# A fused attention and RWKV kernel on one core: in the first group, PE's wait for derived constants stands at their first use, the constants come through ScalarE's queue, and a weight is prepared behind the second output projection

## The edit

Three edits, all on the first group or ahead of it.

1. PE no longer waits for `derived` ahead of its first step. The wait stands in `turn_p` of group 0, step 0.
2. The four small tensors are issued by ACT, ahead of its first wait, and in another order (`cols` first). SP's list has `wv` in their place, behind `wk` and ahead of the transposed `x`, `wq` and the mask.
3. `centre_value_weights` is called in `project` of group 0 behind `project.1`, and so ahead of the transposes (`turn_n`). The four copies to `wvv` are made by DVE, behind its `project.1`, and no longer by ACT ahead of the `tanh`.

```diff
             load_c(0)
             wload("wk", wk[:], ...)
-            wload("columns", consts[:], w["consts"])
-            wload("columns", headb, w["headb"])
-            wload("columns", meanb, w["meanb"])
-            wload("columns", cols[:], w["columns"])
+            wload("wv", wv[:], w["wv"].rearrange("(c p) n -> p c n", p=P))
             load_t(0)
...
             sp.dma_start(nmask[:], mg[0]).then_inc(loaded_m.sem, 16)
-            wload("wv", wv[:], w["wv"].rearrange("(c p) n -> p c n", p=P))
...
             def turn_p(g, n):
+                if first_group(g) and n == 0:
+                    pe.wait_ge(derived, 2)
...
             def project(g, b):
...
+                if first_group(g) and b == 1:
+                    pe.wait_ge(loaded_w["mixes"], W_COUNT["mixes"])
+                    centre_value_weights()
...
             def low(g, _):
                 if first_group(g):
                     pe.wait_ge(loaded_w["mixes"], W_COUNT["mixes"])
-                    centre_value_weights()
...
             pe.wait_ge(zeroed, 3)
-            pe.wait_ge(derived, 2)
...
             def low(g, _):
-                if first_group(g):
-                    for e in range(NC):
-                        act.wait_ge(turned_v, e + 1)
-                        fn(big["wvv"][:, e, :], spare[e], ACT.Copy).then_inc(centred_v, 1)
...
+            for dst, n in ((cols[:], "columns"), (consts[:], "consts"), (headb, "headb"), (meanb, "meanb")):
+                act.dma_start(dst, w[n]).then_inc(loaded_w["columns"], 16)
             act.wait_ge(zeroed, 1)
...
             def project(g, b):                                     # DVE
...
+                if first_group(g) and b == 1:
+                    for e in range(NC):
+                        dve.wait_ge(turned_v, e + 1)
+                        nc.vector.tensor_copy(big["wvv"][:, e, :], spare[e]).then_inc(centred_v, 1)
```

More of the change, by code:

```diff
@@ L605, in share, with centre_value_weights @@
                 last.then_inc(full, 1)
+            def centre_value_weights():
+                for e in range(NC):
+                    if e == 3:
+                        pe.wait_ge(centred_v, 1)
+                    for c in range(NC):
+                        last = mm(spare[e][:, c * P:(c + 1) * P], wv_rows[c // 2][:, c % 2, e * P:(e + 1) * P], centre,
+                                  start=True, stop=True)
+                    last.then_inc(turned_v, 1)
             def project(g, b):
@@ L624, in turn_n @@
                 last.then_inc(full, 1)
-            def centre_value_weights():
-                for e in range(NC):
[L629 to L634, removed]
             def low(g, _):
```

## The computation

```python
q, k, v = hidden @ Wq + bq, ctx @ Wk + bk, ctx @ Wv + bv
attn = softmax(q @ k.T / 4 + mask)
x = _norm((attn @ v) @ Wo + bo + hidden) * gamma + beta
```

```python
xn = _ln(x, ln1_w, ln1_b); sx = _token_shift(xn, state)
xxx = tanh((xn + sx * maa_x) @ maa_w1) ; xxx = matmul(xxx, maa_w2)
x5 = xn + sx * (maa_stack + xxx)             # inputs of w, k, v, r, g
w = exp(-exp(time_decay + tanh(x5[1] @ decay_w1) @ decay_w2))
r, k, v, g = x5[3] @ Wr.T, x5[0] @ Wk.T, x5[2] @ Wv.T, silu(x5[4] @ Wg.T)
s = a + w * s, out = r . (u * a + s), a = k v^T     # a scan over 128 tokens
att = groupnorm(out) * gn_w + gn_b
x = x + (att * g) @ Wo.T                     # then ln2 and the feed-forward part
```

## Baseline

| | |
|---|---|
| median of 3 runs | 2274.32 us (2273.31 to 2276.19) |
| the profiled execution | 2273.57 us |
| its span in the trace | 2271.8 us |
| PE busy | 2143.0 us, 94% |
| DVE busy | 1953.2 us, 86% |
| ACT busy | 1260.9 us, 56% |
| POOL busy | 585.4 us, 26% |
| DMA | 69.88 MB |

### Its profile

One profiled execution on the slowest core, in us unless ns is written; L12 is line 12 of the kernel. 1 busy time (PEld: TensorE's weight loads), 2 busy tenths in 40 slices (PEclk: granted clock), 3 DMA queues, 4 the chain that ended last, 5 costly groups with the idle time before them and its releaser, 6 DMA issues. The chain is left out here.

```text
span 2271.8 us, 41733 instructions
## 1 busy us (share of the span) xinstructions
PE 2143.0 (94%) x14176; PEld 1477.1 (65%) x14176; DVE 1953.2 (86%) x4863; ACT 1260.9 (56%) x4405; POOL 585.4 (26%) x700
## 2 busy tenths in 40 slices
PE   7796999999999999999999999999999999999876
PEld 4574766667676666767667676766767676676533
DVE  2277989989898998989899898989989898998982
ACT  5555383845738384573838457383845738384312
POOL 1312232142223214222331422232142223314200
PEclk7898999999999999999999999999999999999977
DMA  8001001010010101001010100101010010100000
GB/s 282 31 20 31 2 11 50 11 50 11 16 35 11 50 11 50 11 16 36 11 50 11 50 11 14 38 11 50 11 50 11 11 41 11 50 2 29 1 19 10
DMA packets 48978, 69.88 MB, mean 31 GB/s; under 512 B 20512, under 2 KB 26656, under 8 KB 48768
## 3 DMA queue, kind: packets, MB, share of 16 engines
q1 hardware_dynamic: 48768, 67.21, 9.0%
HBM read 50.42 MB, written 16.78 MB: 30 GB/s over the span
## 5 line engine op out<-in xcount | busy, mean ns | idle before, releaser
L1237 DVE TENSOR_TENSOR_SCAN st<-ws,st 128x256 f32<-128x256 f32 x1024 | 637.7, 686 | 0.1
L866 ACT ACTIVATE probs_or_mixes<-probs_or_mixes,least 128x128 f32<-128x128 f32 x1024 | 399.0, 403 | 100.1 <-DVE least L1184 99.1
L1226 DVE TENSOR_TENSOR st<-bank_pair,kT 128x1016 f32<-128x1016 f32 x256 | 308.2, 1204 | 87.9 <-PE bank_pair L721 87.9
L1247 DVE TENSOR_TENSOR st<-st,rT 128x1024 f32<-128x1024 f32 x256 | 318.1, 1243 | 0.0
L1126 POOL TENSOR_SCALAR rstd<-rstd 128x1 f32<-128x1 f32 x96 | 26.6, 277 | 1099.9 <-ACT cin L899 599.9
L1184 DVE CUSTOM_DVE_ANT_0 probs_or_mixes<-bank,nmask 128x128 f32<-128x128 f32 x1024 | 231.2, 285 | 82.4 <-PE bank L568 76.8
L1120 POOL TENSOR_TENSOR probs_or_mixes<-probs_or_mixes 128x512 f32<-128x512 f32 x160 | 190.2, 1221 | 341.2 <-DVE probs_or_mixes L1278 341.2
L866 ACT ACTIVATION_READ_ACCUMULATOR probs_or_mixes<-probs_or_mixes,least 128x1 f32 x1024 | 206.7, 202 | 0.0
L721 PE MATMUL bank_pair<-v_hi,sel 32*128 32x256 f32 x1024 | 194.1, 340 | 10.6 <-DVE st L1226 10.4
L721 PE MATMUL bank_pair<-v_lo,sel 32*128 32x256 f32 x1024 | 166.8, 286 | 0.0
L721 PEld LDWEIGHTS bank_pair<-v_hi,sel 32*128 32x128 f32 x1024 | 114.4, 185 | 72.3 <-issue 35.4
(11 more groups left out here) (150 smaller groups left out, 4214.3 us busy)
## 6 DMA issues: line engine op xcount, KB each, us to landing
inputs_turned<-in_ctx_turned SPq DMA_DIRECT2D x16, 512.0 KB, 3.5
inputs_turned<-in_x_turned SPq DMA_DIRECT2D x16, 512.0 KB, 4.4
xin<-in_x SPq DMA_DIRECT2D x16, 512.0 KB, 3.7
x<-xin SPq DMA_DIRECT2D x16, 512.0 KB, 4.1
keep<-x SPq DMA_DIRECT2D x16, 512.0 KB, 3.6
out<-keep SPq DMA_DIRECT2D x32, 256.0 KB, 2.0
nmask<-in_mask SPq DMA_DIRECT2D x16, 128.0 KB, 4.1
wo<-in_wo SPq DMA_DIRECT2D x2, 1024.0 KB, 12.4
```

The source lines that it names most:

```text
L866: last = fn(pr[:, n % 4, j, :], pr[:, n % 4, j, :], ACT.Exp, bias=least[:, n, j:j + 1], scale=-1.0, accum_out=rsum[:, n, j:j + 1])
L1226: tt(dst, src, over(kv, DU, 1), ALU.mult).then_inc(outer.sem, 1)
L1237: last = nc.vector.tensor_tensor_scan(v, ws[:, c].rearrange("p b t -> p (b t)"), v, 0.0, ALU.mult, ALU.add)
L1247: tt(v, v, over(rT[:, u // PER, :], DU, 1), ALU.mult).then_inc(weighed.sem, 1)
```

## Timing with the edit

Run time stayed within half a per cent, down by 0.15%.

| | before | after |
|---|---|---|
| median of 22 runs each, in us | 2275.32 (2271.83 to 2277.86) | 2271.12 (2268.82 to 2274.73) |
| the profiled execution | 2273.57 | 2272.42 |
| its span | 2271.8 | 2270.6 |

The ratio of after to before is 0.9985, with a 95% interval of 0.9979 to 0.9991: the changed kernel takes 3.4 us less (2.0 to 4.8), 0.15%; the two medians of the table lie 4.2 us apart. The gain is less than the 0.2% set as the bound. The measured time lies in the range of 2269.0 to 2277.3; the forecast was 2273.4, a gain of 0.95. Both the gain and the loss of which the forecast was made are in the trace.

The account below looks back on a forecast made before the run. PE, busy 94% of the span, was taken as the bound, with gains possible only where group 0 is alone. Start -2.5, norm +1.55 and 0 behind it gave -0.95 us, so 2273.4 us, range 2269.0 to 2277.3.

Parts of the forecast that it names:

- The term: Start of group 0: `query` starts when `wq` lands, at 12.5 instead of 14.98, a gain of 2.5 us.
- its bytes are only exchanged in order: Start transfers: with the DMA engines full, `wq` behind `wv` lands 0.75 us later, at 12.5 instead of 11.75.
- The lower branch: Start: `value` can fall into the low clock, taking 1.9 us more, leaving a gain of 1 to 2 us.
- at the latest: Start: DVE derives the constants off the path, at the latest from 7.57 to 9.70 us.
- The mechanism: Norm of group 0: clock falls in 7.3 us of PE idling; `low` takes 3.78, not 1.89, ending 1.55 us later.
- Zero was taken for what follows `low`: Norm from `low_rank` on: between +1.2 us if begun cold and -3.2 if the clock is back; 0 taken.
- The clock stays up through the norm: Rival, norm of group 0: `low` takes 1.89 us, sum -2.8 us, 2271.5; chance 0.10.
- The start wins next to nothing: Rival, start: second queue delays `wk`, `value` runs cold, `query` at 14.5; sum +1.0 us, 2275.4; chance 0.12.
- the clock moved: Two score-loop rivals: more full clock, -6.9 us, 2267.5, chance 0.15; less, +6.2 us, 2280.5, chance 0.08.
- the sign that the prediction named: Score loop: a clearly different share of full clock from 20 to 56 us would show the prediction wrong.

Follow-up runs that it names:

- e3: Only the third edit (products behind the second projection, copies on DVE) on the kernel before, start unchanged; ratio to before 1.0011.
- e1: Only the first edit against the kernel before: PE's wait for `derived` moved to `turn_p`, transfers in the old order; ratio to before 1.0004.
- e4: Against e2, the four small tensors go back from ACT's queue to SP's, behind `wv`; ratio to before 0.9969.
- e5: The changed kernel plus eight unread 128x256 products on PE between group 0's transposes and `low`; ratio to before 0.9971.
- e2: The changed kernel without the third edit: start edits only, products and copies of the value weight where they were before; ratio to before 0.9977.
- e10: The same kernel as e2, the start edits without the third, timed again on another chip; ratio to before 0.9969.
- e7: Start edits without the third, plus 22 unread products ahead of the transposes in groups 0 and 1 and eight before group 1's `low`; ratio to before 0.9941.
- a9_after: The changed kernel run again with no edit, on another chip; ratio to before 0.9988.
- e8_holes_and_end: e7 plus unread products in seven of PE's pauses in the last group; ratio to before 0.9922, median 2259.92 us.

## Looking back

### Why the prediction was right or wrong

**The start.** DVE's wait held `key` back, but what held `query` back was the landing of `wv`, at 13.1 us in the earlier trace rows and in e3 with the same start. In e3 `key` begins 1 us sooner (8.06), PE then waits 1.34 us for `wv`, and `query` starts at 15.04 all the same; e1 shows that the wait alone is worth nothing. It is `wv` moved ahead that lets the other edits pay. The term was mis-sized: 2.5 us were taken, because `wq` was to land at 12.5. It lands at 11.0 to 11.5 in the ten profiles with both edits, and at 12.2 with the small tensors back on SP. The step that failed is "its bytes are only exchanged in order": more bytes moved in the same time (352 GB/s in the changed kernel from 2 to 12 us, 339 in e4). That the small transfers beside large ones leave less time unused would explain it, and is not shown apart from the earlier issue of `wq` (2.80 against 4.70). The gain in `query` is then set by PE's own chain, and turns on whether `value` is warm: 3.55 us in the profile of the changed kernel, 2.45 and 2.82 in its repetitions. The lower branch, `value` at the low clock, was named in the prediction. The sentence that DVE would be done by 9.70 "at the latest" was wrong as well: `meanb` came later on ACT's queue, and DVE was done at 10.32. It cost nothing.

The Trainium skill, DMA: Bandwidth & Descriptors, section "Issuing engines are not separate DMA queues", says that a second issuer saves issue time alone. By the landing of `wq` (11.4 against 12.2) and the 369 against 318 GB/s from 6 to 8 us, the trace does not agree in this stretch of small transfers, as far as one profile of e4 tells; by the time of the whole kernel no difference is to be seen.

**The norm.** The mechanism was right: the clock fell in the hole, the transposes ran at the low clock, `low` took 3.75 us (3.78 forecast), and copies and products were hidden. Zero was taken for what follows `low`; from the end of `low` to `proj_r` it is 12.84 us before and 12.51, 12.80 and 12.83 in the three profiles of the changed kernel. e3 and e5 settle for `low` that it is the clock, and not the copies or the place of the products. What the prediction did not have is a cost far behind the norm. From the transposes of group 0 to the end of the span ("norm" and "rest" together) the three profiles of the changed kernel and e3 take 2190.3 to 2190.9 us; before, e1, e2 and e10 take 2187.8 to 2188.4. The third edit so costs about 2.2 us in e3 against before, 1.3 of them in the norm and 0.9 in the last group (see the end of this document), where 1.55 was forecast.

The Trainium skill, TensorE: Matmul & The Clock Gate, section "HAM oscillation — how this bites in real kernels", says that short bursts of matmuls between waits are each begun at the throttled clock. The traces with the third edit agree: the transposes take 1.97 us behind an idle time of 7.36, and `low` 3.75 behind one of 4.36.

**The sum.** The forecast was -0.95 and the measurement -3.4 us (-2.0 to -4.8). The two profiles that it was made for differ by -1.2 us in their spans, near the forecast, but the terms in it are not those forecast: -3.55 at `query` instead of -2.5, +0.14 in the loop, +1.3 in the norm instead of +1.55, and +0.9 in the rest, where nothing was taken. The errors cancel in part, and that is luck. The other 2 us lie between one execution and the next. The forecast stood on a profile of 2273.57 and a median of three, 2274.32, while the median of 22 runs is 2275.32: the profiled execution of before was one of its quicker ones, and that of the changed kernel (2272.42) one of its slower ones. In the same way the start edits bring `query` forward by 3.4 and 3.6 us in e2 and e10, and measured 5.2 and 7.0; the third edit costs 2.2 us in the profile of e3, and measured 2.5. What the typical execution of before loses beyond its one profile stays open: no second profile of it was taken. That `value` is sometimes cold there too would fit, and is not shown.

**The rivals.** "The clock stays up through the norm" fell in every profile with the third edit. "The start wins next to nothing" fell in the changed kernel and is what the wait alone gives. In the score loop the clock moved: full clock ended at about 27 instead of 30 us and came back at about 54 instead of 57, that is with the earlier start. Over the whole stretch from 20 to 56 us the mean granted clock is 0.69 before and 0.67 in the changed kernel, and the loop's length stayed (54.14 and 54.28): the full clock moved and did not change its share, so the sign that the prediction named did not come. Over all kernels the loop ranges from 51.3 to 55.1 us without relation to the edits.

### What to carry to other kernels

Before work is moved out of a pause of TensorE, look at what it does for the clock of the work behind the pause: here 16 products at the back of a hole were worth more than hidden at its front, and eight matmuls that nobody reads brought `low` to the same 1.89 us. A wait at the head of an engine is only worth removing together with what is late next; removed alone, it let PE start early, pause, and go cold. And a change of 0.15% needs the lengths of stages from several profiles, since start and loop vary by more than that with the code unchanged.

### What the runs showed of the hardware that was not expected

- In e1 the granted clock fell at 12.0 us, in a pause of PE from 8.86 to 13.50, and `value` took 3.78 us where it takes 2.05 before. `key`, right ahead of the pause, had run at the low clock but for its end.
- Up to about 12 us the granted clock reads 1.00, while `key` runs at half speed in every kernel (3.4 to 3.8 us, as at 96.59 us in the earlier trace rows where 0.50 is shown). In the first microseconds the column can't be read for the speed; the lengths can.
- From the last group's transposes ahead of `low` to the end of the span, all six profiles of kernels with the third edit take 205.5 to 205.7 us. Of the seven without it and without unread products in that stretch, five take 204.0 to 204.5, e7 takes 203.4 and e4 205.8. In all six with the third edit the step at about 2080 us runs at the low clock, and `proj_r` behind it starts 0.9 us later in the stretch; in all seven without it the step runs at full clock (a9_after and then e10_start):

```profile
2079.78 0.65 PE L667 MATMUL bank<-probs_or_mixes,dw 128*32 128x256 f32 x2
```

```profile
2080.96 0.39 PE L665 MATMUL bank<-probs_or_mixes,dw 128*32 128x256 f32 x2
```

  These kernels run the same instructions on PE there. That about 1 us of the third edit's cost comes so late is seen in every profile with it; what e4 loses, it loses behind this step. Why the clock is low at that place with the third edit and not without it stays open.
- The start edits and unread matmuls in the pauses of the first, second and last group are together worth 0.78% of a kernel whose PE is busy 94% of the time. The unread matmuls alone are worth 9.7 us of it, 0.43%, against the start edits without them on the same chip (e4_start_on_sp, which has the small tensors on SP, 2269.66, and e8_holes_and_end, 2259.92).
